# A software-pipelined Flamingo block: a new order of the instructions and eight pairs in flight

## The diff under test

The order of one step changes on all five instruction streams, and with it the stage at which a unit is done. `STAGES` is 8, so there are 39 steps instead of 37; the deepest one used by a compute engine is `p[5]` (the last addition), where it was `p[4]`. PSUM banks are dealt out anew. TensorE's waits for banks follow the new order. ScalarE has six `fetch_` activations in a step instead of eight. The number and shapes of all other instructions per pair are unchanged.

```diff
         table = sb("table", [P, 12])
 
         banks = [ctx.enter_context(nc.psum_tensor(f"bank{i}", [P, 512], F32)) for i in range(8)]
-        STAGES = 6
+        STAGES = 8
         X_T = 3
         QUERIES = 3
         C_T = 3
         KEYS = 3
         VALUES = 4
-        O_PROJ = 3
+        O_PROJ = 4
         X2_T = 2
         LOGITS = 2
-        MIX_T = 4
+        MIX_T = 3
         COMB = 4
-        S_BANK = [1, 0, 2, 1, 1, 0, 1, 0]
-        T_BANK = [0, 1, 0, 1, 1, 0, 1, 2]
-        E_BANK = [5, 2, 6, 5, 2, 6, 5, 6]
+        S_BANK = [1, 2, 0, 1, 0, 2, 0, 1]
+        T_BANK = [2, 0, 0, 1, 0, 1, 0, 1]
+        E_BANK = [5, 6, 2, 6, 5, 2, 6, 5]
         O_BANK = [7, 7]
-        ROW_BANK = [3, 3]
+        ROW_BANK = [3, 4]
         EARLY_BANK = [0, 1, 2]
-        PREP_BANK = [5, 6, 7, 2]
+        PREP_BANK = [5, 6, 7, 3]
         N_PREP = 4
```

The order of the units in one step, with the conditions on the pair left out (`p[k]` is the pair that entered k steps ago):

```diff
@@ tensor: prepare_late @@
-                pe.wait_ge(max_ready, 3)
+                pe.wait_ge(q32_ready, 2)
@@ tensor: step (the turn(...) waits ahead of the units follow the new order and banks) @@
- scores_T(p[2], 4); scores_T(p[2], 5); times_v(p[2], 0); transpose_context(p[0]); times_v(p[2], 1);
- scores_T(p[2], 6); scores_T(p[2], 7); expert_unit(p[4], 6); scores(p[1], 0); scores(p[1], 1);
- scores(p[1], 2); expert_unit(p[4], 7); keys(p[0]); scores(p[1], 3); times_v(p[2], 2);
- transpose_xn2(p[3]); times_v(p[2], 3); scores(p[1], 4); transpose_maxima(p[1], 0); scores(p[1], 5);
- router_logits(p[3]); transpose_mixture(p[4]); transpose_xn(p[0]); transpose_logits(p[3]);
- scores(p[1], 6); scores(p[1], 7); expert_unit(p[3], 0); queries(p[0]); expert_unit(p[3], 1);
- expert_unit(p[3], 2); scores_T(p[1], 0); scores_T(p[1], 1); transpose_maxima(p[1], 1); combination(p[4]);
- expert_unit(p[3], 3); expert_unit(p[3], 4); values(p[0]); scores_T(p[1], 2); scores_T(p[1], 3);
- output_projection(p[2]); expert_unit(p[3], 5);
+ transpose_context(p[0]); scores_T(p[2], 3); scores_T(p[2], 4); output_projection(p[3]);
+ expert_unit(p[4], 5); values(p[1]); expert_unit(p[4], 6); scores(p[1], 0); scores(p[1], 1);
+ scores(p[1], 2); expert_unit(p[4], 7); keys(p[0]); scores(p[1], 3); transpose_xn2(p[3]);
+ times_v(p[2], 0); scores(p[1], 4); scores_T(p[2], 5); transpose_maxima(p[1], 0); router_logits(p[3]);
+ times_v(p[2], 1); transpose_xn(p[0]); transpose_logits(p[3]); scores_T(p[2], 6); scores_T(p[2], 7);
+ expert_unit(p[3], 0); expert_unit(p[3], 1); scores(p[1], 5); scores(p[1], 6); queries(p[0]);
+ times_v(p[2], 2); scores_T(p[1], 0); scores(p[1], 7); transpose_mixture(p[4]); times_v(p[2], 3);
+ scores_T(p[1], 1); expert_unit(p[3], 2); transpose_maxima(p[1], 1); scores_T(p[1], 2);
+ expert_unit(p[3], 3); combination(p[4]); expert_unit(p[3], 4);
@@ scalar: the order of one step @@
- silu(p[4], 5); fetch_exp(1); exps(p[2], 4); exps(p[2], 5); context_hi(p[0]); exps(p[2], 6);
- exps(p[2], 7); fetch_silu(2); silu(p[4], 6); norm_1(p[0]); norm_2(p[3]); silu(p[4], 7); fetch_exp(3);
- keys_out(p[0]); xn2_hi(p[3]); values_out(p[1]); rows_out(p[1], 0); logits_out(p[3]); xn_hi(p[0]);
- router_exp(p[3]); fetch_silu(4); mixture_hi(p[4]); silu(p[3], 0); queries_out(p[0]); silu(p[3], 1);
- fetch_exp(5); exps(p[1], 0); exps(p[1], 1); fetch_silu(6); silu(p[3], 2); rows_out(p[1], 1);
- attention_hi(p[2]); silu(p[3], 3); fetch_exp(7); exps(p[1], 2); exps(p[1], 3); fetch_silu(8);
- silu(p[3], 4);
+ silu(p[4], 3); fetch_exp(1); attention_hi(p[3]); exps(p[2], 3); exps(p[2], 4); fetch_silu(2);
+ silu(p[4], 4); silu(p[4], 5); context_hi(p[0]); silu(p[4], 6); norm_2(p[3]); norm_1(p[0]); silu(p[4], 7);
+ fetch_exp(3); keys_out(p[0]); xn2_hi(p[3]); exps(p[2], 5); rows_out(p[1], 0); logits_out(p[3]);
+ xn_hi(p[0]); router_exp(p[3]); exps(p[2], 6); exps(p[2], 7); fetch_silu(4); silu(p[3], 0); silu(p[3], 1);
+ fetch_exp(5); queries_out(p[0]); exps(p[1], 0); mixture_hi(p[4]); values_out(p[1]); exps(p[1], 1);
+ rows_out(p[1], 1); exps(p[1], 2); fetch_silu(6); silu(p[3], 2);
@@ vector: the order of one step @@
- statistics_2(p[3]); accumulate(p[4], 2); statistics_1(p[0]); normalise(p[2], 0); context_lo(p[0]); row_max(p[1], 0);
- row_max(p[1], 1); row_max(p[1], 2); row_max(p[1], 3); accumulate(p[4], 3); xn2_lo(p[3]);
- row_max(p[1], 4); row_max(p[1], 5); xn_lo(p[0]); router_max(p[3]); row_max(p[1], 6);
- router_compare(p[3]); row_max(p[1], 7); mixture_lo(p[4]); router_weights(p[3]); accumulate(p[3], 0);
- normalise(p[2], 1); finish(p[4]); attention_lo(p[2]); accumulate(p[3], 1); add_residual(p[2]);
+ statistics_1(p[0]); finish(p[5]); attention_lo(p[3]); accumulate(p[4], 1); add_residual(p[3]);
+ statistics_2(p[3]); accumulate(p[4], 2); context_lo(p[0]); row_max(p[1], 0); row_max(p[1], 1); row_max(p[1], 2);
+ row_max(p[1], 3); xn2_lo(p[3]); row_max(p[1], 4); accumulate(p[4], 3); router_max(p[3]); xn_lo(p[0]);
+ normalise(p[2], 0); router_compare(p[3]); row_max(p[1], 5); row_max(p[1], 6); router_weights(p[3]);
+ row_max(p[1], 7); accumulate(p[3], 0); mixture_lo(p[4]); normalise(p[2], 1);
@@ gpsimd: the order of one step @@
- deviation_1(p[0]); mask(p[2], 4); mask(p[2], 5); mask(p[2], 6); mask(p[2], 7); bias_residual(p[2]);
- split_maxima(p[1], 0); first_keys(p[0]); rest_keys(p[0]); count_before(p[3]); split_maxima(p[1], 1);
- first_queries(p[0]); rest_queries(p[0]); mask(p[1], 0); mask(p[1], 1); keep_x1(p[3]); mask(p[1], 2);
- mask(p[1], 3); deviation_2(p[2]);
+ keep_x1(p[4]); deviation_1(p[0]); deviation_2(p[3]); mask(p[2], 2); mask(p[2], 3); bias_residual(p[2]);
+ split_maxima(p[1], 0); first_keys(p[0]); mask(p[2], 4); rest_keys(p[0]); mask(p[2], 5); mask(p[2], 6);
+ mask(p[2], 7); count_before(p[3]); first_queries(p[0]); split_maxima(p[1], 1); rest_queries(p[0]);
+ mask(p[1], 0); mask(p[1], 1);
@@ sync: the order of one step @@
- load_context(p[0]); load_x(p[0]); store(p[5]); stack_maxima(p[2], 1 half[2]);
- stack_queries(p[1] half[1]); stack_maxima(p[1], 0 half[1]); stack_keys(p[0] half[0]);
- load_residual(p[1]);
+ load_residual(p[4]); load_x(p[2]); stack_maxima(p[4], 0 half[4]); stack_keys(p[3] half[3]);
+ stack_maxima(p[4], 1 half[4]); stack_queries(p[3] half[3]); store(p[7]); load_context(p[1]);
```

More of the change, by code:

```diff
@@ L405, in step @@
                 half = halves(r)
[L406 to L410, removed]
-                if on[2]:
-                    stack_maxima(p[2], 1, half[2])
-                if on[1]:
[L414 to L419, removed]
+                if on[4]:
+                    load_residual(p[4])
+                if on[2]:
+                    load_x(p[2])
+                if on[4]:
+                    stack_maxima(p[4], 0, half[4])
+                if on[3]:
+                    stack_keys(p[3], half[3])
+                if on[4]:
+                    stack_maxima(p[4], 1, half[4])
+                if on[3]:
+                    stack_queries(p[3], half[3])
+                if on[7]:
+                    store(p[7])
+                if on[1]:
+                    load_context(p[1])
             step(0, 0)
@@ L615, in step @@
                 half = halves(r)
[L616 to L625, removed]
@@ L626, in step @@
                 if on[0]:
[L627 to L629 removed]
+                    turn((mTl_ready, p[4] - 1, 1, 1), (q32_ready, p[0] - 1, 1, 1), (xTl_ready, p[0] - 1, 1, 1),
+                         (row_ready, p[1] - 1, 2, 1), (k32_ready, p[0] - 1, 1, 1), (cTl_ready, p[0] - 1, 1, 1))
@@ L630, in step @@
                     transpose_context(p[0])
                 if on[2]:
[L632 to L638, removed]
@@ L639, in step @@
-                    scores_T(p[2], 7, half[2])
+                    turn((max_ready, p[1] - 1, 8, 8), (exp_ready, p[2] - 1, 8, 8), (exp_ready, p[2] - 1, 8, 6),
+                         (max_ready, p[1] - 1, 8, 4), (max_ready, p[1] - 1, 8, 1), (exp_ready, p[2] - 1, 8, 4))
+                    scores_T(p[2], 3, half[2])
+                    turn((exp_ready, p[1] - 1, 8, 3), (exp_ready, p[1] - 1, 8, 2), (max_ready, p[1] - 1, 8, 7),
+                         (exp_ready, p[2] - 1, 8, 7), (max_ready, p[1] - 1, 8, 5), (max_ready, p[1] - 1, 8, 3),
+                         (exp_ready, p[2] - 1, 8, 5))
@@ new lines, in step @@
+                    scores_T(p[2], 4, half[2])
+                if on[3]:
+                    turn((y_ready, p[4] - 1, 1, 1), (row_ready, p[1] - 1, 2, 2), (v_ready, p[1] - 1, 2, 2),
+                         (x1_ready, p[3] - 1, 1, 1))
+                    output_projection(p[3])
+                if on[4]:
+                    turn((acc_step, p[3] - 1, 16, 8), (exp_ready, p[1] - 1, 8, 1), (max_ready, p[1] - 1, 8, 6),
+                         (rsub_ready, p[3] - 1, 1, 1), (x2l_ready, p[3] - 1, 1, 1), (max_ready, p[1] - 1, 8, 2),
+                         (acc_step, p[4] - 1, 16, 12))
+                    expert_unit(p[4], 5)
@@ L640, in step @@
+                if on[1]:
+                    turn((x1_ready, p[3], 1, 1), (y_ready, p[4] - 1, 1, 1), (row_ready, p[1] - 1, 2, 2),
+                         (v_ready, p[1] - 1, 2, 2))
+                    values(p[1])
```

(248 more changed lines are left out.)

65 lines of the change are left out of this document (7 added, 58 removed).

## What the kernel has to compute

```python
# x, ctx: (64, 128, 256)
q = (layernorm(x) @ wq.T + bq) * 16**-0.5     # 16 heads of 16
k = ctx @ wk.T + bk
v = ctx @ wv.T + bv
attn = softmax(where(c <= r, q @ k.T, -inf))  # 128 tokens: one block, so causal
x = x + tanh(g_xattn) * ((attn @ v) @ wo.T + bo)

t = layernorm(x)
probs = softmax(t @ gate_w.T)                 # 8 experts
top2_w, top2_idx = top_k(probs, 2)
expert_out = silu(t @ expert_w.T + expert_b)  # all 8, 256 x 256 each
mixed = sum(expert_out[top2_idx] * top2_w)
x = x + tanh(g_ffn) * (mixed @ combine_w.T)
```

## Where the time went without the edit

| | |
|---|---|
| timed, median of 3 | 1068.67 us |
| the profiled execution, its own time | 1066.81 us |
| its span in the profile | 1065.1 us |
| TensorE matmul busy | 994.8 us (93%) |
| ScalarE busy | 887.9 us (83%) |
| VectorE busy | 854.8 us (80%) |
| GpSimd busy | 577.7 us (54%) |
| mean granted TensorE clock | 0.977 |

### Profiler output for the unedited kernel

The page is one execution under the profiler, slowest core; times in us unless marked ns, Lnnn a source line. Parts: engine busy times, 40 slices in busy tenths (PEclk is TensorE's granted clock), DMA queues, the critical chain, the costliest instruction groups (busy, mean ns, idle before and its releaser), DMA issues.

```text
span 1065.1 us, 31485 instructions
## 1 busy us (share of the span) xinstructions
PE 994.8 (93%) x10558; PEld 822.7 (77%) x10558; DVE 854.8 (80%) x3539; ACT 887.9 (83%) x1647; POOL 577.7 (54%) x1029
## 2 busy tenths in 40 slices
PE   4486999999999999999999999999999999999976
PEld 3365888888888888888888888888888888888755
DVE  6565888888888888888888888888888888888864
ACT  2153988888899888888998888889988888898876
POOL 2355655665565556655655566556655665655310
PEclk9598999999999999999999999999999999999998
DMA  6556555453455654544565545345555444454000
GB/s 166 79 87 90 91 101 98 78 85 70 81 96 102 101 94 83 77 75 81 98 101 101 95 81 77 73 81 100 101 101 95 80 76 76 80 101 81 22 11 20
DMA packets 101552, 90.18 MB, mean 85 GB/s; under 512 B 15880, under 2 KB 101392, under 8 KB 101392
## 3 DMA queue, kind: packets, MB, share of 16 engines
q1 hardware_dynamic: 101392, 88.18, 47.5%
HBM read 28.89 MB, written 8.39 MB: 35 GB/s over the span
## 4 chain that ended last, share of the span: by engine, by line
PE 48%; ACT 34%; issue 9%; DVE 5%; DMA 2%; SPq 2%; POOL 1%; ACTq 0%; DVEq 0%; POOLq 0%
PE bank L510 20%; PE bank L452 9%; ACT L907 7%; ACT L904 6%; ACT eT_own L799 6%; PE bank L443 5%; ACT xn L792 4%; ACT bank L824 4%; PE bank L434 4%; PE bank L482 2%; PE bank L466 2%; PE bank L498 2%; PE bank L572 2%; DVE x2T_lo L989 2%; ACT k L869 2%
## 5 line engine op out<-in xcount | busy, mean ns | idle before, releaser
L1087 DVE CUSTOM_DVE_ANT_0 unused<-bank,cst 128x128 f32<-128x128 f32 x1024 | 228.2, 286 | 25.9 <-PE bank L466 25.0
L510 PE MATMUL bank<-ew_hi,x2T_hi 128*128 128x512 f32 x512 | 211.1, 412 | 3.5 <-DVE mix L1115 3.5
L510 PE MATMUL bank<-ew_lo,x2T_hi 128*128 128x512 f32 x512 | 202.6, 396 | 0.0
L510 PE MATMUL bank<-ew_hi,x2T_lo 128*128 128x512 f32 x512 | 202.6, 396 | 0.0
L1115 DVE SCALAR_TENSOR_TENSOR mix<-bank,w_tok,mix 128x256 f32<-128x256 f32 x448 | 186.5, 475 | 19.3 <-ACT bank L824 19.3
L907 ACT ACT_TABLE_LOAD x128 | 164.2, 1283 | 2.2
L904 ACT ACT_TABLE_LOAD x128 | 164.2, 1283 | 2.2
L824 ACT ACTIVATE bank<-bank 128x512 f32<-128x512 f32 x256 | 148.7, 582 | 1.7 <-PE bank L510 0.9
L1096 DVE RECIPROCAL inv_sum<-bank 128x256 f32<-128x256 f32 x64 | 111.1, 1736 | 8.2 <-PE bank L498 8.1
L510 PEld LDWEIGHTS bank<-ew_hi,x2T_lo 128*128 128x128 f32 x512 | 96.4, 188 | 23.2
L510 PEld LDWEIGHTS bank<-ew_hi,x2T_hi 128*128 128x128 f32 x512 | 96.7, 189 | 20.2 <-DVE mix L1115 5.1
(11 more groups left out here) (143 smaller groups left out, 2439.9 us busy)
## 6 DMA issues: line engine op xcount, KB each, us to landing
KS<-k_part SPq DMA_DIRECT2D x192, 128.0 KB, 4.5
QS<-q_part SPq DMA_DIRECT2D x192, 128.0 KB, 4.6
c_in<-in_ctx_dram SPq DMA_DIRECT2D x32, 256.0 KB, 5.4
x_in<-in_x_dram SPq DMA_DIRECT2D x32, 256.0 KB, 5.6
x_res<-in_x_dram SPq DMA_DIRECT2D x32, 256.0 KB, 5.3
out_dram<-y SPq DMA_DIRECT2D x32, 256.0 KB, 2.3
w_nat<-in_L_ffn_expert_w_dram SPq DMA_DIRECT2D x8, 256.0 KB, 5.3
QS<-max_row SPq DMA_DIRECT2D x128, 4.0 KB, 1.8
```

The lines of the kernel that those rows point to most:

```text
L510: last = mm(bank[:, :], l, r, start=n == 0, stop=n == len(terms) - 1)
L1087: last = v.tensor_tensor_reduce(unused[:, u % 2, g, :], bank[:, g * P:(g + 1) * P], causal, -1.0, 3.4e38, ALU.add, ALU.min, accum_out=neg_ ...
```

## Timing with the edit

Change in run time: +4.3%.

The kernel became slower: 1114.36 us, the median of 4 runs, against 1068.88 us for the kernel before beside it. The ratio is 1.0427, with a 95% interval of 1.0401 to 1.0453. The forecast was 1066 us, within 1052 to 1079 us.

A forecast was written before the change was run, and what follows sets the result against it. The prediction took TensorE to bound the kernel in its repeating step. Its terms, -5.6 (gap) + 8.6 (changes of kind) - 5.1 (emptying) = -2.1 us, gave about 1066 us, 8 times in 10 within 1052 to 1079 us.

The forecast's parts named there:

- TensorE bounds the kernel: Repeating step, 400 to 700 us: TensorE busy 297.15 of 300 us, so a step of some 30.5 us gives back little.
- Table loads are off TensorE's path: ScalarE, each step: two fewer loads of 1283 ns, 82 us over 32 pairs, can only remove waits while TensorE is full.
- Half of the gap ahead of the router logits: TensorE's 0.35 us wait per step for VectorE's low part: half counted as removed, 32 x 0.35 / 2 = 5.6 us saved.
- Changes of kind on TensorE: Between neighbouring units of the new step: three more switches between matmul kinds at about 0.09 us, 8.6 us lost in all.
- The emptying: Where the pipeline empties: two loads fewer for each of the last two expert pairs, 4 x 1.283 = 5.1 us saved.
- The case against the forecast: Whole kernel: gap stays or moves, four more changes of kind per step cost 11.5 us, the end gives nothing: 1080 us.
- "slower": Whole kernel: the outcome of a time over 0.2% above the kernel before, given chance 0.36.

## Review

### Why the prediction was wrong

**The main cause.** The new order put one copy on ScalarE, the rounding of the attention output to its high part, behind a load of the exponential's table. The copy doesn't need that table. Its input was ready 3.2 us before it began, and TensorE's output projection, which reads it, came 1.03 us late in a step that grew by 1.41 us. With that copy alone moved ahead of the load the new kernel took 1075.2 instead of 1114.4 us: 39 of the 45.5 us lost. A second case of the same kind, the eviction of the queries behind the next load, held up the transposes of the expert mixture by 0.34 us in a step, since the new dealing of PSUM banks gives them the bank that it empties; moving it alone gave 1100.6 us. With both moved the new order took 1063.5 us, less than the 1068.7 us of the kernel before beside it. In the kernel before, the same copy put behind the load cost 31.5 us.

**TensorE bounds the kernel, so a step can give back little.** This was right, and useful as a bound on the gain only. An engine that is busy 297 of 300 us can't be made much faster by a new order, but any wait that the order adds is paid whole. The range treated both sides alike: 14 us down, 13 us up. With one late operand, 1 us late in a step, the time was far outside it.

**Table loads are off TensorE's path; taking two away can only remove waits.** This step failed, and it hid the loss. It priced the loads by their number. The number fell, ScalarE's busy time fell by 76.6 us, and TensorE waited longer. The remaining loads count by what stands behind them. The page before already had loads on the path. Of the chain of work that ended last, over a third was ScalarE's and 13% of the span its two lines of table loads, L907 (7%) and L904 (6%). By engine, the kernel before and, below it, the new order with both instructions moved:

```profile
PE 48%; ACT 34%; issue 9%; DVE 5%; DMA 2%; SPq 2%; POOL 1%; ACTq 0%; DVEq 0%; POOLq 0%
PE 73%; ACT 13%; issue 6%; DVE 5%; DMA 1%; SPq 1%; POOL 1%; ACTq 0%; POOLq 0%; DVEq 0%
```

In a step of the kernel before, this chain left TensorE at 516.2, ran through ScalarE's list with three whole loads and a part of a fourth, and came back to TensorE at the router logits at 531.9. TensorE was full beside it and waited only 0.35 us at the end, so ScalarE's list had next to no slack. I followed only the chain to the router logits through ScalarE's new list and not the one to the output projection. That one was to be seen in the diff: the old list reads `silu(p[3], 2)`, `rows_out(p[1], 1)`, `attention_hi(p[2])`, `silu(p[3], 3)`, `fetch_exp(7)`; the new one reads `silu(p[4], 3)`, `fetch_exp(1)`, `attention_hi(p[3])`. The old slack was 1.3 us, read from the trace before: VectorE's low part, made from the copy, was ready at 514.88 and the projection began at 516.18. One load of 1.28 us with its one-element activation takes that up.

**Half of the gap ahead of the router logits goes, 5.6 us.** This step failed too. The gap grew: the logits started 0.79 us late, where it was 0.53 us. ScalarE has the last SiLU, its load, the keys' eviction and the high part ahead of them as before. The prediction named that chain and then subtracted a gain from it all the same. With the copy and the eviction moved the logits were still 0.80 us late.

**Changes of kind on TensorE cost 8.6 us.** The number of changes was wrong, and they added nothing here. The single cost was read rightly: 0.08 to 0.11 us for the first start after most changes. But some changes are free (f32 matmuls of 128 rows followed by transposes, or by bf16 scores), and with those left out I count 18 such places in a step before and 17 after. Without its late starts TensorE's step became 0.2 us shorter, and 0.36 us shorter with the copy and the eviction moved.

**The emptying gives 5.1 us.** It took 11.9 us more instead: 129.5 us from the last transpose of the context to the end, against 117.6 us. Some 1.6 us of that is only where this transpose stands in the step. The waits act there too: with the copy and the eviction moved it was 122.7 us. The 5.1 us that remain lie ahead of the last output projection: from the last transpose of the context to it 77.8 us before and 83.4 us with both moved. From that projection to the end, where the four loads were to be saved, it took 39.8 us before and 39.3 us with both moved, so that stretch gave 0.5 us. Why the first part grew by more than the 1.6 us was not tried. The filling did get shorter, the first expert matmul coming at 105.2 instead of 108.1 us.

**The case against the forecast** was that the gap of 0.35 us in a step stays or moves to a new wait as long, that changes of kind cost 11.5 us and that the end gives nothing, for 1080 us. A new wait was the right kind of cost; the late starts of the projection and the mixture's transposes were 1.37 us together, four times its size. The chance given to "slower" was 0.36.

The Trainium skill, in "ScalarE: Activation LUTs", section "Table sets: the hidden batching unit", says that cheap functions such as copy and identity are in every set. The traces agree: the copy ran at 513.55 between two SiLUs with no load around it. The same section advises to batch activations by set. The new order does that and removes a quarter of the loads, and here it lost 4.3%, because two activations that run under either table stood behind a load. With these two moved ahead it gained 0.6%.

### What to carry to other kernels

When an order is rewritten on an engine that works through one list, take each instruction that feeds the bounding engine and ask what now stands ahead of it, table loads first: a load costs its own 1.28 us for whatever is queued behind it, needed or not. An operation that works under any table, and whose result the bounding engine needs soon, belongs ahead of a load, not behind it. Ask the same of a changed PSUM bank: whose eviction must now come first, and what stands ahead of that. For an engine that is 99% busy in the repeating part, price a reordering by the slack of each of its operands, since here it won at most some tenths of a microsecond in a step and lost 1.4, and follow a wait past the engine that it is booked on: here VectorE was named, and ScalarE's list was the cause.

### What the runs showed of the hardware

One position of one 0.61 us instruction was worth 39 us in one kernel and 31.5 us in the other, with the same number of loads, the same work and the same granted clock.

A switch of tables took less than I would have allowed for. The load began at 534.16, directly after the last SiLU ended, and the first useful activation, the copy, began at 535.56: 1.40 us, the one-element activation included. The Trainium skill, in "ScalarE: Activation LUTs", section "What ACT_TABLE_LOAD costs", gives 1283 ns for the load, which these traces show to the nanosecond, and about 1380 ns for a drain beside it, 2.66 us in all. These traces show no such second part, and the measurement decides.

A change between matmuls on the full array and those on 32-column tiles took about 0.11 us in the traces of both kernels: the next start came 0.33 us after a group that otherwise takes 0.22 (530.33 to 530.66 before, 528.35 to 528.68 after). The Trainium skill, in "TensorEngine Tiling (Array Packing)", section "Key Properties", says that a change of tiling mode drains TensorE. The traces show a pause at such a change, with that price; whether it is a drain they don't show, and the number type changes at these places as well.
